# Six-stage decoder on one core: one-slice GpSimd adds, another order in the 128-wide attention, three-pass products and late value products in the other attentions

### Which function is being tuned?

```python
# sa: 16 heads of 32, causal
att = softmax(where(causal, -1e9, q @ k.T / sqrt(32))); out = (att @ v) @ w_out
# ma: heads over the 512 model columns; x and context are (batch, 128, 512)
q = xs @ W_q; k, v = split(cs @ W_kv); out = softmax(q * 64**-0.5 @ k.T) @ v @ W_out + b_out
# sb: 16 heads of 128, causal, width 2048
qkv = x @ Wqkv + bqkv; out = softmax(where(causal, q @ k.T / sqrt(128), NEG)) @ v @ Wout + bout
# gq: 32 query heads of 16, 8 key heads
out = softmax(q @ k.T / 4) @ v @ Wfc.T + bfc
# last MLP: weights are looked up
w = lut[idx]          # 16 entries
```

### What does the change do?

- sa and gq: the output product goes from one fp32 call to three passes; ScalarE copies the high part of the head outputs, VectorE subtracts for the low part. The value products come after the first scores.
- ma: the projections and the output product go to three passes, with splits of the inputs and weights on ScalarE and VectorE; projections get a PSUM bank apart from the transposes and at most one a step; the value product of a pair of heads is issued in one step, not two.
- sb: GpSimd adds slices of 520 columns one by one (15 instructions a lookup, 7 before). VectorE makes the terms before the low part of the weight pack; where a head has value products, the query bias comes last. The normalising moves from VectorE to ScalarE, as two instructions a tile.

```diff
@@ short_attention
-        wo = st.sb("wo", [P, KD, D])
+        wo = split("wo", [P, KD, D])
-                    for k in range(KD):
-                        ins = pe.matmul(ybank[:, :], oT[:, k, j * P:(j + 1) * P], wo[:, k, :], start=k == 0, stop=k == KD - 1)
+                    pairs = [pair for k in range(KD) for pair in parts(cut(oT, ALL, k, slice(j * P, (j + 1) * P)), cut(wo, ALL, k, ALL))]
+                    for i, (a, b) in enumerate(pairs):
+                        ins = pe.matmul(ybank[:, :], a, b, start=i == 0, stop=i == len(pairs) - 1)
...
                 for p in range(LOOK):
                     score(p)
+                for j in range(GB):
+                    value_product(j)
@@ model_axis_attention
-                if kind == "Q":
-                    ins = pe.matmul(bank[:, :], wq_s[:, cols], xn[:, 0, :], start=True, stop=True)
...
+                for i, (wp, ip) in enumerate(PARTS):
+                    if kind == "Q":
+                        ins = pe.matmul(bank[:, :], wq_s[wp][:, cols], xn_s[ip][:, :], start=i == 0, stop=i == 2)
...
+                    for i, (wp, op) in enumerate(PARTS):
+                        ins = pe.matmul(ebank[:, :], wo[wp][:, m, :], oT[op][:, m, :],
+                                        start=m == 0 and i == 0, stop=m == PAIRS - 1 and i == 2)
@@ self_attention_128, GpSimd
-                t = terms[half]
-                add(n, count, t[:, 0:4, :], t[:, 0:4, :], t[:, 4:8, :])
-                add(n, count + 1, t[:, 0:2, :], t[:, 0:2, :], t[:, 2:4, :])
-                add(n, count + 2, out, t[:, 0, :], t[:, 1, :])
+                t = [terms[half][:, j, :] for j in range(HALF)]
+                level(n, count, half, [(t[j], t[j], t[4 + j]) for j in range(4)])
+                level(n, count + 1, half, [(t[j], t[j], t[2 + j]) for j in range(2)])
+                level(n, count + 2, half, [(out, t[0], t[1])])
@@ self_attention_128, VectorE
                 for h in range(HEADS):
+                    crowded = h % GB == 0
                     if h > 0:
                         row_max(n0 + h, h)
                         o_low_part(n0 + (h - 1), h - 1)
                         invert_sums(n0 + h)
-                    if made_in(("Q", h + 1), last):
-                        q_out(n0 + (h + 1), h + 1)
-                    low_pack(n0 + (h + 2), h + 2)
+                        if not crowded:
+                            if made_in(("Q", h + 1), last):
+                                q_out(n0 + (h + 1), h + 1)
+                        make_terms(g * (HEADS // 2) + h // 2, h % 2)
...
+                        low_pack(n0 + (h + 2), h + 2)
                     if h % GB in (1, 2) and not (last and h // GB == QUADS - 1):
                         low_quad(g * QUADS + (h // GB + 1), h % GB - 1)
+                    if crowded:
+                        q_out(n0 + (h + 1), h + 1)
...
-                    make_terms(g * (HEADS // 2) + h // 2, h % 2)
@@ self_attention_128, ScalarE
+                        act.activation(xn[:, j, :], x[:, j, :], ACT.Identity, bias=negmean[:, j:j + 1]).then_inc(centred, 1)
...
+                        ins = act.mul(xn[:, j, :], xn[:, j, :], tmp[3][:, j:j + 1])
```

More of the change, by code:

```diff
@@ L216, in short_attention @@
         probsT = st.sb("probsT", [P, KEPT, C * P])
-        oT = st.sb("oT", [P, C, GT])
+        oT = split("oT", [P, C, GT])
         y = st.sb("y", [P, GB, D])
@@ L364, in group, with value_out @@
                                           kmask[:, :].unsqueeze(2).broadcast_to([P, E, GT // 2]), ALU.mult).then_inc(free, 1)
-                for j in range(GB):
+                def value_out(j):
                     bank, free = bank_of(("V", j))
@@ L423, in group @@
                 row_max(1)
-                for p in range(-1, STEPS + 3):
+                if E == 1:
+                    invert_sums(0)
+                    row_max(2)
+                    row_max(3)
+                    invert_sums(1)
+                    for j in range(GB):
+                        value_out(j)
+                else:
+                    value_out(0)
+                    invert_sums(0)
+                    value_out(1)
+                    row_max(2)
+                    invert_sums(1)
+                    value_out(2)
+                    row_max(3)
+                    value_out(3)
+                for p in range(STEPS + 3):
                     if 2 * p + 2 < U:
@@ L486, in probs_out, with heads_out @@
                     act.copy(probsT[:, u % KEPT, :], bank[:, :]).then_inc(free, 1)
+                def heads_out(j):
+                    act.wait_ge(av_done, g * QUADS + (j + 1) * E)
+                    act.copy(oT[0][:, :, j * P:(j + 1) * P],
+                             obank[:, :].rearrange("p (c q) -> p c q", c=C)).then_inc(o_high, 1)
                 exps(0)
                 exps(1)
-                for p in range(STEPS):
+                for p in range(STEPS + 2):
+                    if p + 1 in out_at:
+                        heads_out(out_at[p + 1])
                     for u in (2 * p + 2, 2 * p + 3):
@@ L555, in group, with value_product @@
                         product(g, ("K", m), [(wk[:, k, :], src[:, k, m * GT // 2:(m + 1) * GT // 2]) for k in range(KD)])
-                for j in range(GB):
+                def value_product(j):
                     cols = slice(j * P, (j + 1) * P)
@@ L640, in model_axis_attention, with extra, split @@
     SCALE = DH ** -0.5
[L642 to L649, removed]
+    EXTRAS = {2: ("V", 0), 3: ("V", 1), 4: ("V", 2), 5: ("V", 3), 7: ("Q", 0), 8: ("K", 0), 9: ("Q", 1),
+              10: ("K", 1), 11: ("Q", 2), 12: ("K", 2), 13: ("Q", 3), 14: ("K", 3)}
+    OUT_STEP = 6
+    PARTS = ((0, 0), (0, 1), (1, 0))
+    order = list(EXTRAS.values())
     first_uses = [(kind, m) for m in range(PAIRS) for kind in "QK"]
-    FIRST, WORK = len(first_uses), len(uses_of(False))
-    assert FIRST % 2 == 0 and WORK % 2 == 0
-    index = {last: {key: i for i, key in enumerate(uses_of(last))} for last in (False, True)}
+    def extra(s, last):
+        key = EXTRAS.get(s)
+        return None if key is None or (last and key[0] != "V") else key
     with Stage(nc, "ma") as st:
-        wq_s = st.sb("wq", [P, HEADS * DH])
-        wkv_s = st.sb("wkv", [P, 2 * HEADS * DH])
-        wo = st.sb("wo", [P, PAIRS, P])
+        def split(name, shape):
+            return [st.sb(f"{name}_{n}", shape, F32R) for n in ("high", "low")]
+        wq_raw, wq_s = st.sb("wq_raw", [P, HEADS * DH]), split("wq", [P, HEADS * DH])
+        wkv_raw, wkv_s = st.sb("wkv_raw", [P, 2 * HEADS * DH]), split("wkv", [P, 2 * HEADS * DH])
+        wo_raw, wo = st.sb("wo_raw", [P, PAIRS, P]), split("wo", [P, PAIRS, P])
         bo = st.sb("bo", [P, 1])
@@ L667, in model_axis_attention @@
         c_s = st.sb("ctx", [P, D])
-        qT = [st.sb(f"qT_{n}", [P, PAIRS, D], F32R) for n in ("high", "low")]
-        kT = [st.sb(f"kT_{n}", [P, PAIRS, D], F32R) for n in ("high", "low")]
+        xn_s, c_split = split("xn_split", [P, D]), split("ctx_split", [P, D])
+        qT, kT = split("qT", [P, PAIRS, D]), split("kT", [P, PAIRS, D])
         v = st.sb("v", [P, T, HEADS, DH])
@@ L675, in model_axis_attention @@
         probsT = [[st.sb(f"probsT{i}_{e}", [P, T, D]) for e in range(2)] for i in range(2)]
-        oT = st.sb("oT", [P, PAIRS, D])
+        oT = split("oT", [P, PAIRS, D])
         y = st.sb("y", [P, D])
@@ L680, in model_axis_attention @@
         obank = st.bank("obank")
-        y_bank = st.bank("y_bank")
-        w_in, x_in_s, ctx_in, xres_in, stored = (st.sem(s) for s in ("w_in", "x_in", "ctx_in", "xres_in", "stored"))
-        consts, made = st.sem("consts"), st.sem("made")
+        ebank = st.bank("ebank")
+        first_banks = [ebank] + work
+        wq_in, wkv_in, wo_in, bo_in, x_in_s, ctx_in, xres_in, stored = (
+            st.sem(s) for s in ("wq_in", "wkv_in", "wo_in", "bo_in", "x_in", "ctx_in", "xres_in", "stored"))
+        w_high, w_ready = st.sem("w_high"), st.sem("w_ready")
+        xn_high, xn_split_ready, c_high, c_ready, o_high = (
+            st.sem(s) for s in ("xn_high", "xn_split_ready", "c_high", "c_ready", "o_high"))
+        consts, ident_made = st.sem("consts"), st.sem("ident_made")
         chain, var_ready, rstd_ready, xn_ready = (st.sem(s) for s in ("chain", "var_ready", "rstd_ready", "xn_ready"))
-        work_done = st.sem("work_done")
-        work_free = [st.sem(f"work_free{i}") for i in range(2)]
+        t_done, e_done, e_free, first_done, first_free = (
+            st.sem(s) for s in ("t_done", "e_done", "e_free", "first_done", "first_free"))
+        t_copied = [st.sem(f"t_copied{i}") for i in range(2)]
         high_ready, scores_done, negmax_ready, exps_ready, rsum_ready, probs_ready, av_done, o_copied = (
@@ L698, in over_batches, with made, bank_of, freed @@
             body(BATCHES - 1, False, True)
[L700 to L721, removed]
+        def made(eng, b, key):
+            if b is None:
```

(135 more changed lines are left out.)

212 lines of the change are left out of this document (133 added, 79 removed).

### What did one profiled run look like?

The page is one execution under the profiler, slowest core; times in us unless marked ns, Lnnn a source line. Parts: engine busy times, 40 slices in busy tenths (PEclk is TensorE's granted clock), DMA queues, the critical chain, the costliest instruction groups (busy, mean ns, idle before and its releaser), DMA issues. The chain is left out here.

```text
span 3606.6 us, 53878 instructions
## 1 busy us (share of the span) xinstructions
PE 3158.0 (88%) x17332; PEld 2118.4 (59%) x17332; DVE 2030.2 (56%) x4041; ACT 1737.8 (48%) x4658; POOL 1493.9 (41%) x1101
## 2 busy tenths in 40 slices
PE   8997999999999994465598998999898699969999
PEld 6674444444444442222277777777777577747777
DVE  4433666666666663888556666666656466542221
ACT  4333666666666664445444444444444366641111
POOL 2111555455554552111157667567667444410000
PEclk9998999999999997777699999999999799989999
DMA  2111000000000003111232232322322311031000
GB/s 82 35 58 36 9 21 12 23 12 15 20 12 23 12 9 122 35 35 44 68 108 94 89 110 86 117 94 70 115 83 74 106 49 49 25 142 35 35 23 12
DMA packets 76080, 198.23 MB, mean 55 GB/s; under 512 B 5792, under 2 KB 7328, under 8 KB 72736
## 3 DMA queue, kind: packets, MB, share of 16 engines
q1 hardware_dynamic: 75936, 196.27, 16.4%
HBM read 162.56 MB, written 33.69 MB: 54 GB/s over the span
## 5 line engine op out<-in xcount | busy, mean ns | idle before, releaser
L780 POOL TENSOR_TENSOR ma_probs<-ma_probs,ma_rsum 128x512 f32<-128x512 f32 x512 | 520.3, 1040 | 486.8 <-DVE ma_rsum L800 486.7
L1575 POOL TENSOR_TENSOR sb_terms<-sb_terms 128x1040 f32<-128x1040 f32 (+2 forms) x160 | 518.7, 3242 | 339.4 <-DVE sb_terms L1658 331.9
L794 DVE TENSOR_REDUCE ma_negmax<-ma_scores 128x1 f32<-128x512 f32 x512 | 327.2, 681 | 123.7 <-PE ma_scores L936 122.9
L861 ACT ACTIVATE ma_probs<-ma_scores,ma_negmax 128x512 f32<-128x512 f32 x512 | 347.7, 686 | 20.9 <-DVE ma_negmax L794 16.1
L945 PE MATMUL ma_work<-ma_ident,ma_probs 128*128 128x128 f32 x2048 | 308.2, 283 | 10.3 <-DVE ma_kT_low L808 7.0
L945 PEld LDWEIGHTS ma_work<-ma_ident,ma_probs 128*128 128x128 f32 x2048 | 216.3, 140 | 136.1 <-issue 112.5
L883 ACT COPY ma_probsT<-ma_work 128x512 f32<-128x512 f32 x256 | 149.9, 586 | 212.5 <-PE ma_work L945 212.4
L956 PE MATMUL ma_obank<-ma_probsT,ma_v 128*64 128x512 f32 x1024 | 247.7, 605 | 0.8 <-ACT ma_probsT L883 0.8
L1658 DVE TENSOR_SCALAR sb_terms<-sb_idx,sb_table 128x520 f32<-128x520 int32 x512 | 241.2, 540 | 0.0
L1732 ACT ACTIVATE sb_probs<-sb_ring,sb_negmax 128x128 f32<-128x128 f32 x256 | 90.5, 366 | 283.5 <-DVE sb_negmax L1633 283.5
L1615 DVE TENSOR_TENSOR sb_w_low<-sb_w_raw,sb_w_high 128x1536 fp32r<-128x1536 f32 x66 | 153.3, 2323 | 106.4 <-ACT sb_w_high L1720 106.4
(11 more groups left out here) (319 smaller groups left out, 7563.2 us busy)
## 6 DMA issues: line engine op xcount, KB each, us to landing
sb_w_raw<-in_sb_packs SPq DMA_DIRECT2D x66, 768.0 KB, 4.7
sb_wv_raw<-in_sb_w_quads SPq DMA_DIRECT2D x16, 1024.0 KB, 5.4
sb_idx<-in_tm_indices SPq DMA_DIRECT2D x32, 260.0 KB, 2.7
looked_up<-sb_found SPq DMA_DIRECT2D x32, 260.0 KB, 5.1
tm_row_low<-looked_up SPq DMA_DIRECT2D x5, 1040.0 KB, 12.1
sa_x<-in_x SPq DMA_DIRECT2D x4, 1024.0 KB, 9.2
sa_xres<-in_x SPq DMA_DIRECT2D x4, 1024.0 KB, 8.2
stream<-sa_y SPq DMA_DIRECT2D x4, 1024.0 KB, 5.3
```

Source lines behind the costliest of these rows:

```text
L780: pool.tensor_tensor(probs[:, r, :], probs[:, r, :], rsum[:, r:r + 1].broadcast_to([P, D]), ALU.mult).then_inc(probs_ready, 1)
L794: dve.tensor_reduce(negmax[:, u % KEPT:u % KEPT + 1], scores[u % RING][:, :], AX.X, ALU.max, negate=True).then_inc(negmax_ready, 1)
L861: act.activation(probs[:, r, :], scores[u % RING][:, :], ACT.Exp, bias=negmax[:, r:r + 1], accum_out=sums[:, r:r + 1]).then_inc(exps_ready, 1)
L1575: pool.tensor_tensor(out, left, right, ALU.add).then_inc(sums_made, 1)
```

### How long did it take before?

| | us |
|---|---|
| median of 3 runs | 3610.42 |
| the profiled execution, its own time | 3608.54 |
| span of that execution | 3606.6 |
| TensorE matmul busy | 3158.0 (88%) |
| VectorE busy | 2030.2 (56%) |
| ScalarE busy | 1737.8 (48%) |
| GpSimd busy | 1493.9 (41%) |
| granted TensorE clock, mean | 0.934 |

### Did it help?

New time over old: 0.998, so close to no change.

The kernel after takes 3607.85 us (median of 20 runs, 3601.50 to 3611.91), the kernel before 3614.17 us in the same comparison (20 runs). The ratio is 0.998, interval 0.9974 to 0.9986: 0.2% faster, where 4% was forecast.

What follows compares the result with a forecast made beforehand. The prediction took TensorE to set the pace where the change acts, its largest term plain arithmetic there. Gains of 70 + 30 + 45 = 145 us gave 3465 us, range 3390 to 3550.

Steps and rivals of the forecast that it cites:

- 70 us in the 512-wide attention: ma: three passes take 0.70 us against 1.06 for an fp32 product, saving up to 92 us; 70 counted.
- 30 in the two short attentions: sa and gq: 128 output products change to three passes, up to 46 us; 30 counted, as eviction becomes two steps.
- 45 in the 128-wide one: sb: half of the output product's 59.6 us wait and the clock loss behind it comes back, 45 us.
- one-slice adds as costing what whole ones cost: sb, GpSimd: adds only change size; at 1164 ns a slice, 15 pieces cost what 7 instructions did.
- the rival by which the kernel would end slower: sb: each one-slice piece costs 2258 ns, 32 lookups 1085 us, VectorE waits; about 3640 us; slower given 0.06.

### Why was the prediction wrong?

The forecast was 3465 us as a sum of three gains: 70 us in the 512-wide attention, 30 in the two short attentions, 45 in the 128-wide one. By stage lengths the 512-wide attention became 81.0 us shorter and the 128-wide one 16.2, but the two short ones together became 92.1 us longer, and the time hardly moved (3614.17 to 3607.85 us, ratio 0.998).

**Main cause: the place of ScalarE's new copy.** In the short attentions the change lets ScalarE copy the high part of each 128-row block's head outputs, and puts that copy at the head of a step (one turn of the loop over pairs of score tiles), ahead of the exponentials of the next two tiles. ScalarE then stands still until TensorE has done the value product of that same step, 87.9 us in 16 waits in the first stage, while exponentials whose inputs are there stand behind it. The softmax no longer runs ahead, and TensorE's wait for exponentials before new scores rises there from 8.4 to 30.2 us. Moving only this copy behind the exponentials and the copy of the probabilities took the kernel from 3607.85 to 3473.34 us, and that wait of TensorE's to 2.9; giving ScalarE, in place of VectorE, one such copy at that place in the kernel before, with nothing else of the change, took it from 3611.66 to 3775.16. The Trainium skill, page "PSUM — Partial Sum Buffer", section "Engine vs sequencer instructions", says that the queues of ScalarE, VectorE and GpSimd are strictly first in, first out. The trace agrees: behind one wait of 3.38 us ahead of the copy, the exponential that was ready starts 0.48 us after the copy does.

**The step that failed** is the one that counted a gain of 30 us for the two short attentions. It took 46 us of saved passes and cut them because "the eviction becomes two steps on two engines". It priced the length of the two steps and put at nothing the wait of the first, which holds whatever stands behind it in its engine's order. The runs show a loss of 92.1 us in its place. TensorE, which the forecast took as setting the pace there, was busy 311.3 of 340.1 us in the first stage before, and 318.1 of 389.3 after. Built up in one order, by stage lengths of the two short attentions together: the copy put ahead of the exponentials, alone, +167.3 us; three passes and their two-step split with it, 36.4 less; late value products, 38.8 less; in all +92.1. Added in another order the parts might share it out otherwise.

With the copy moved, the same stages are 39.7 us shorter than before, so a gain near 30 was there to be had with another order, but not for the reason given. The output products of both stages, reckoned from each matmul's start to the next one's, took 109.9 us before and 95.3 with the copy moved: 14.6 us saved and not up to 46, since in a row of four an fp32 product held TensorE 0.86 us and not 1.06. No run takes the other 25 apart. That the whole forecast of 145 us stands close to the 139 measured with that one move is luck: the 512-wide attention gave 79.8 us there, the short ones 39.7 and the 128-wide one 17.4, so two terms that came out larger make up for one that came out smaller.

**The 512-wide attention: the number came out, the price did not.** The forecast took 1.06 us for an fp32 product and 0.70 for its three passes, 0.36 saved in each of 256 products, 92 in all, and counted 70. The stage got 81.0 us shorter. But over the whole stage, from each matmul's start to the next one's and without idle time, the products took 252.2 us before and 205.6 after, 0.99 and 0.80 us each: 46.6 us saved. TensorE's busy time fell by 89.7 us (1014.1 to 924.4), and most of the rest lies in the transposes of the probabilities, 293.6 us before and 253.0 after for the same 2048, which the forecast left out. So the agreement is partly luck. Which part of the change made the transposes cheaper, the PSUM bank that they no longer share with projections or the new order of the steps, no run shows.

**The 128-wide attention: right mechanism, wrong size.** The output product's wait for the head's low part fell from 59.6 to 7.3 us, more than the half that was expected. But the forecast counted that wait, and the low clock behind it, as gone and not as moved. The terms now stand ahead of the pack's low part, and the projections wait 31.6 us for it. The passes of the output product took 22.0 us less (204.7 to 182.7, from start to start), but those of the projections 17.5 more (549.0 to 566.5); the stage's mean granted clock is 0.95 before and after. With the terms put back behind the pack, and normalising still on ScalarE, the wait for the head's output came back at 56.6 us and the stage took 1043.5 us against 1019.9; the kernel before took 1036.1. So the order gave 23.6 us, and no gain of the other parts shows.

**The adds: neither the gain nor the loss.** The forecast took one-slice adds as costing what whole ones cost, 1164 ns a slice; the rival by which the kernel would end slower had each piece at 2258 ns, 1085 us of adds in all, "over 100 us more" than the stage lasts. (It lasts 1036 us, so it would have been 49 more.) A piece of the 416 that the trace lists together took 1619 ns on average, and none under 1268. GpSimd's busy time in the stage rose from 678.9 to 784.4 us and stayed below the stage's length. With the adds of before in the kernel after, the time was 3608.00 us: no difference.

What stays open: the 128-wide attention with the terms put back took 7.4 us more than before the change (1043.5 against 1036.1). The same code of this stage took between 1012.4 and 1019.9 us in four runs, so that difference is not read here, and normalising on ScalarE was not tried alone.

### What carries over to other kernels?

When work moves to another engine, ask what it waits for and what stands behind it in that engine's order: a copy of 0.59 us placed ahead of exponentials that were ready cost 134 us, more than all the passes that it served to save. A wait that the profile shows on one product can reappear on the next thing that the reordered engine delivers, so price a reordering by all of its deliveries. Before a forecast by stage sums, check each stage's new instruction for the step at which its input comes, not only for its duration. Price a product from the row in which it stands: an fp32 product that held TensorE 1.06 us between other work held it 0.86 in a row of four. When a stage's total agrees, look at its parts before calling the forecast right.

### What did the runs show of the hardware?

**A wait of TensorE costs more than its idle time.** In the first stage TensorE's granted clock was 0.96 before, 0.91 after and 1.00 with the copy moved. Of the 68.0 us that moving the copy took off that stage (389.3 to 321.3), 28.1 are TensorE's busy time for the same work (318.1 to 290.0; 20 of 2176 matmul records are missing from the second) and 39.9 its idle time. One such place in the kernel after: from 155.0 us TensorE works 0.62 us and then idles for 3.52, up to 159.14, and the granted clock is still 1.00; from 159.14 to 164.0 us, with TensorE busy throughout, it is 0.52, about the lower of its two levels (1.2 of 2.4 GHz). The same mask products take 0.60 us at 151.89 and 0.91 at 159.14.

**VectorE's terms wait for GpSimd's adds.** The terms took 540 ns on average before and 819 after, with the same instruction:

```profile
L1658 DVE TENSOR_SCALAR sb_terms<-sb_idx,sb_table 128x520 f32<-128x520 int32 x512 | 241.2, 540 | 0.0
```

Taken one by one, a term with no add beside it took 480 ns in either kernel. Over 600 ns took 30 of 512 before, all beside GpSimd's work, and 173 after. With the terms put back behind the pack there were 99, and the mean was 668 ns. The Trainium skill, page "SBUF — State Buffer", section "SBUF: two separate sides", calls the port pair that VectorE and GpSimd share an exclusive lock that is held for a whole instruction. The trace agrees: in the run with the adds of before, a term that starts 0.13 us into an add of two slices lasts to just behind its end, and so does the next term beside an add of one slice (1.54 us against 1.38):

```profile
1812.18 2.46 POOL L1668 TENSOR_TENSOR sb_terms<-sb_terms 128x1040 f32<-128x1040 f32 x1
1812.31 2.61 DVE L1751 TENSOR_SCALAR sb_terms<-sb_idx,sb_table 128x520 f32<-128x520 int32 x1
```

So shorter adds hold a term for less each time: the longest term was 2705 ns with whole adds and 1637 ns with one-slice adds. But more terms met one, 173 against 135, so the mean (779 and 819 ns) did not fall, and the time did not change.
